# One product per batch in place of one product over a block-diagonal pair, in an attention on TensorE

### What does this kernel compute?

```python
xi = x.reshape(n, c, N)
K = jnp.einsum('oc,ncs->nos', Wk, xi) + bk[None, :, None]
Q = jnp.einsum('oc,ncs->nos', Wq, xi) + bq[None, :, None]
V = jnp.einsum('oc,ncs->nos', Wv, xi) + bv[None, :, None]
Kh = jax.nn.softmax(Kh, axis=3)      # over the tokens
Qh = jax.nn.softmax(Qh, axis=2)      # over the 8 channels of a head
ctx = jnp.einsum('nhks,nhvs->nhkv', Kh, Vh)
att = jnp.einsum('nhkv,nhks->nhvs', ctx, Qh)
rep = jnp.einsum('ov,nvs->nos', Wr, agg) + br[None, :, None]
out = rep + xi
```

### What was edited?

Each product with two diagonal blocks is made as two products of one block each, one per batch r. `queries` and `attended` use the upper and the lower 64 rows of the array (contraction over 64 partitions), and each batch writes a PSUM bank of its own, seven groups of 64 columns. `key_tokens` uses the left and the right 64 columns of the array and writes only the two diagonal blocks of its result. The order of values in PSUM changes from (group, batch) to (batch, group), so VectorE's reading of them changes, and the queries' normalisation, which has to write the old order, becomes two instructions. ScalarE copies the two diagonal blocks with two instructions, into a tile that is zeroed at the start. The bias of the queries is made at partitions 0 to 2 and 64 to 66, each step as two instructions.

```diff
--- before.py
+++ after.py
@@ -104,7 +104,7 @@
 LN_ACT = ["square"]
 CENTRE = ["sum", "mean", "centred"]
 KMX = ["max2", "max", "shift"]
-QSM = ["max", "sub", "sum", "rec", "norm"]
+QSM = ["max", "sub", "sum", "rec", "norm0", "norm"]
 KSM = ["sum", "rec"]
 SCP = ["xt0", "xt1", "z0", "z1"]
 SCA = ["xt0", "xt1", "z0", "z1", "abs", "exp", "log"]
@@ -227,8 +227,8 @@
         ph = take([128, 6, 8]); phi = take([128, 8], I32)
 
         wk = take([128, 128]); wq = take([128, 128]); wv = take([128, 128]); wrt = take([128, D]); hm = take([128, 128])
-        bk = take([128, 1]); bq = take([NPARTS, 512]); bql = take([NPARTS, 512]); bqh = take([NPARTS, 3, 512], BF16)
-        bqp = take([NPARTS, 512], BF16); one3 = take([NPARTS, 128], BF16); cin = take([D + 1, 128 + D]); cvec = take([128, D])
+        bk = take([128, 1]); bq = take([D + NPARTS, 512]); bql = take([D + NPARTS, 512]); bqh = take([D + NPARTS, 3, 512], BF16)
+        bqp = take([D + NPARTS, 512], BF16); one3 = take([D + NPARTS, 128], BF16); cin = take([D + 1, 128 + D]); cvec = take([128, D])
         xi = take([128, 2, SW]); kmx = take([128, 2, 4]); ke = take([128, S]); ksum = take([128, 2, 4])
         xit = take([P, 2, J * 128]); et = take([P, J * 128]); gt = take([128, 128]); ctm = take([128, 128]); mixn = take([128, 128])
         qmx = take([P, 2 * J * HEADS]); qs = take([P, J * 128]); qsm = take([P, 2 * J * HEADS]); qn = take([P, J * 128]); qt = take([128, S])
@@ -394,7 +394,8 @@
             load_windows(0)
             sp.dma_start(idm[:, :], ident).then_inc(s_id, 16)
             load_windows(1)
-            sp.dma_start(bq, att_bq).then_inc(s_bq, 16)
+            for r in range(2):
+                sp.dma_start(bq[D * r:D * r + NPARTS, :], att_bq).then_inc(s_bq, 16)
             for dst, src in ((wk, att_k), (wq, att_q), (wv, att_v), (wrt, att_r), (bk, att_bk), (cin, att_c), (hm, head_mask)):
                 sp.dma_start(dst, src).then_inc(s_w, 16)
             for q in range(2, B // 2):
@@ -704,11 +705,12 @@
 
                 if t:
                     pe.wait_ge(qt_act, 2 * t)
-                for n, w in enumerate((512, 384)):
-                    pe.matmul(ps[0:P, 4 + n, 0:w], one3[:, 0:P], bqp[:, 0:w], start=True, stop=False)
+                for r in range(2):
+                    pe.matmul(ps[0:P, 4 + r, 0:J * D], one3[D * r:D * r + NPARTS, 0:P], bqp[D * r:D * r + NPARTS, 0:J * D], start=True, stop=False)
                 for j in range(J):
-                    last = pe.matmul(ps[0:P, 4 + j // JA, j % JA * 128:(j % JA + 1) * 128], xi[:, t % 2, j:S:J], wq,
-                                     start=False, stop=j in (JA - 1, J - 1))
+                    for r in range(2):
+                        last = pe.matmul(ps[0:P, 4 + r, j * D:j * D + D], xi[D * r:D * r + D, t % 2, j:S:J], wq[D * r:D * r + D, D * r:D * r + D],
+                                         start=False, stop=(j == J - 1))
                 last.then_inc(q_pe, 1)
 
             def keys_turned(t):
@@ -732,13 +734,14 @@
                 pe.wait_ge(xit_act, t + 1)
                 pe.wait_ge(et_act, t + 1)
                 for j in range(J):
-                    last = pe.matmul(ps[:, 2, 0:128], xit[:, t % 2, j * 128:(j + 1) * 128], et[:, j * 128:(j + 1) * 128],
-                                     start=(j == 0), stop=(j == J - 1))
+                    for r in range(2):
+                        of = slice(j * 128 + D * r, j * 128 + D * r + D)
+                        last = pe.matmul(ps[D * r:D * r + D, 2, D * r:D * r + D], xit[:, t % 2, of], et[:, of], start=(j == 0), stop=(j == J - 1))
                 last.then_inc(g_pe, 1)
 
             def context(t):
 
-                pe.wait_ge(g_act, t + 1)
+                pe.wait_ge(g_act, 2 * t + 2)
                 pe.matmul(ps[:, 3, 0:128], wv, gt, start=True, stop=True).then_inc(ctx_pe, 1)
 
             def mixed(t):
@@ -755,14 +758,15 @@
                 if t < B // 2 - 1:
                     pe.wait_ge(xit_act, t + 2)
                 for j in range(J):
-                    last = pe.matmul(ps[0:P, 6 + j // JA, j % JA * 128:(j % JA + 1) * 128], qt[:, j * P:(j + 1) * P], mixn,
-                                     start=True, stop=True)
+                    for r in range(2):
+                        last = pe.matmul(ps[0:P, 6 + r, j * D:j * D + D], qt[D * r:D * r + D, j * P:(j + 1) * P], mixn[D * r:D * r + D, D * r:D * r + D],
+                                         start=True, stop=True)
                 last.then_inc(out_pe, 1)
 
             pe.wait_ge(s_w, 16 * 7)
             pe.wait_ge(h_set, B)
             pe.matmul(ps[:, 2, 0:D], cin[:, 0:128], cin[:, 128:128 + D], start=True, stop=True).then_inc(c_pe, 1)
-            pe.wait_ge(bq_set, 9)
+            pe.wait_ge(bq_set, 16)
             keys(0)
             tokens_turned(0)
             queries(0)
@@ -1222,7 +1226,8 @@
             def key_tokens_out(t):
 
                 act.wait_ge(g_pe, t + 1)
-                act.activation(gt, ps[:, 2, 0:128], ACT.Copy).then_inc(g_act, 1)
+                for r in range(2):
+                    act.activation(gt[D * r:D * r + D, D * r:D * r + D], ps[D * r:D * r + D, 2, D * r:D * r + D], ACT.Copy).then_inc(g_act, 1)
 
             def queries_out(t):
 
@@ -1534,6 +1539,7 @@
         def _(dve):
             dve.memset(power[:, :, :], -0.5)
             dve.memset(zero[:, :], 0.0).then_inc(tset, 1)
+            dve.memset(gt, 0.0)
             dve.memset(one3, 1.0).then_inc(bq_set, 1)
             dve.memset(mixn, 0.0).then_inc(bq_set, 1)
             dve.wait_ge(s_cw, 48)
@@ -1566,20 +1572,21 @@
             dve.wait_ge(s_ph, 11)
             dve.tensor_tensor(weff[:, :], wr[:, :], wi[:, :], ALU.subtract).then_inc(s_ph, 1)
 
-            dve.wait_ge(s_bq, 16)
+            dve.wait_ge(s_bq, 32)
             dve.wait_ge(s_id, 16)
 
-            def bias_step(ins, count):
-                ins.then_inc(bq_set, 1)
-                dve.wait_ge(bq_set, count)
-
-            bias_step(dve.tensor_copy(bqh[:, 0, :], bq), 3)
-            bias_step(dve.tensor_tensor(bql, bq, bqh[:, 0, :], ALU.subtract), 4)
-            bias_step(dve.tensor_copy(bqh[:, 1, :], bql), 5)
-            bias_step(dve.tensor_tensor(bqh[:, 2, :], bql, bqh[:, 1, :], ALU.subtract), 6)
-            bias_step(dve.tensor_scalar(bqp, bqh[:, 0, :], idm[0:NPARTS, 0:1], None, ALU.mult), 7)
-            bias_step(dve.scalar_tensor_tensor(bqp, bqh[:, 1, :], idm[0:NPARTS, 1:2], bqp, ALU.mult, ALU.add), 8)
-            bias_step(dve.scalar_tensor_tensor(bqp, bqh[:, 2, :], idm[0:NPARTS, 2:3], bqp, ALU.mult, ALU.add), 9)
+            def bias_step(step, build):
+                for r in range(2):
+                    build(slice(D * r, D * r + NPARTS), D * r).then_inc(bq_set, 1)
+                dve.wait_ge(bq_set, 2 * step + 2)
+
+            bias_step(1, lambda p, c: dve.tensor_copy(bqh[p, 0, :], bq[p, :]))
+            bias_step(2, lambda p, c: dve.tensor_tensor(bql[p, :], bq[p, :], bqh[p, 0, :], ALU.subtract))
+            bias_step(3, lambda p, c: dve.tensor_copy(bqh[p, 1, :], bql[p, :]))
+            bias_step(4, lambda p, c: dve.tensor_tensor(bqh[p, 2, :], bql[p, :], bqh[p, 1, :], ALU.subtract))
+            bias_step(5, lambda p, c: dve.tensor_scalar(bqp[p, :], bqh[p, 0, :], idm[p, c:c + 1], None, ALU.mult))
+            bias_step(6, lambda p, c: dve.scalar_tensor_tensor(bqp[p, :], bqh[p, 1, :], idm[p, c + 1:c + 2], bqp[p, :], ALU.mult, ALU.add))
+            bias_step(7, lambda p, c: dve.scalar_tensor_tensor(bqp[p, :], bqh[p, 2, :], idm[p, c + 2:c + 3], bqp[p, :], ALU.mult, ALU.add))
 
             def over_channels(ap):
                 return ap.unsqueeze(2).broadcast_to([P, J, D])
@@ -1610,9 +1617,6 @@
             def heads(ap):
                 return ap.rearrange("p (g k) -> p g k", k=DK)
 
-            def over_head(ap):
-                return ap.unsqueeze(2).broadcast_to([P, 2 * J * HEADS, DK])
-
             def key_max(t):
 
                 m = kmx[:, t % 2, :]
@@ -1623,17 +1627,23 @@
                 dve.wait_ge(kmax_vec, after("max", t, KMX))
                 dve.scalar_tensor_tensor(m[:, 3:4], m[:, 2:3], bk, bk, ALU.subtract, ALU.add).then_inc(kmax_vec, 1)
 
+            def by_batch(ap):
+                return ap.rearrange("p (b g k) -> p b g k", b=2, k=DK)
+
+            def over_batch_head(ap):
+                return ap.rearrange("p (b g) -> p b g", b=2).unsqueeze(3).broadcast_to([P, 2, J * HEADS, DK])
+
             def query_max(t):
 
-                raw = wide_ps[0:P, 4 * 512:4 * 512 + J * 128]
+                raw = ps[0:P, 4:6, 0:J * D].rearrange("p b (g k) -> p b g k", k=DK)
                 dve.wait_ge(q_pe, t + 1)
-                dve.tensor_reduce(qmx, heads(raw), AX, ALU.max).then_inc(qsm_vec, 1)
+                dve.tensor_reduce(qmx.rearrange("p (b g) -> p b g", b=2), raw, AX, ALU.max).then_inc(qsm_vec, 1)
 
             def query_sub(t):
 
-                raw = wide_ps[0:P, 4 * 512:4 * 512 + J * 128]
```

(16 more changed lines are left out.)

### Where does the old version spend its time?

How to read it: one execution, slowest core, us unless ns; L and a number is a source line. 1 busy time by engine, 2 the same in 40 slices (tenths; PEclk the granted TensorE clock), 3 DMA queues, 4 the chain that set the end, 5 groups by cost and what they waited for, 6 DMA issues and landing times. The chain is left out here.

```text
span 750.4 us, 11115 instructions
## 1 busy us (share of the span) xinstructions
PE 534.9 (71%) x3843; PEld 302.3 (40%) x3843; DVE 521.9 (70%) x772; ACT 306.5 (41%) x599; POOL 340.5 (45%) x291
## 2 busy tenths in 40 slices
PE   4995588865443069999874856776768767598886
PEld 1454477622121068888751212221223223154432
DVE  4234467776767148888874997879888999765563
ACT  0222323352121046666654743554364343266452
POOL 2023422225546700005788889557548663733300
PEclk9997688687676559999995676756577775589998
DMA  7221583000000190004213021001002000000001
GB/s 164 70 63 54 217 299 89 0 1 20 18 17 24 27 205 1 0 13 98 42 38 98 12 49 24 2 20 41 0 10 51 1 0 1 0 1 1 21 21 41
DMA packets 42967, 34.83 MB, mean 46 GB/s; under 512 B 29473, under 2 KB 37989, under 8 KB 42928
## 3 DMA queue, kind: packets, MB, share of 16 engines
q1 hardware_dynamic: 37904, 26.74, 13.7%
q0 software_dynamic: 5024, 7.59, 4.0%
HBM read 19.23 MB, written 11.07 MB: 40 GB/s over the span
## 5 line engine op out<-in xcount | busy, mean ns | idle before, releaser
L623 POOL TENSOR_TENSOR rear<-rear 128x736 f32<-128x736 f32 x64 | 113.5, 1779 | 77.7 <-PE ps L1054 52.3
L1063 PE MATMUL ps<-front,mid 96*128 96x512 bf16 (+1 forms) x256 | 78.6, 418 | 55.3 <-DVE rear L1996 46.8
L2033 DVE TENSOR_TENSOR_SCAN rear<-ps,rear 128x736 f32<-128x736 f32 x64 | 107.5, 1680 | 8.7 <-ACT ps L1468 7.5
L541 POOL DMA_INDIRECT front<-y_dram,sli x56 | 62.6, 1117 | 97.5 <-DMA y_dram<-front 82.4
L1853 DVE TENSOR_TENSOR mid<-ps,mid 128x768 f32<-128x768 f32 x80 | 72.6, 949 | 22.3 <-PE ps L903 22.3
L515 POOL DMA_INDIRECT sorted_dram<-rows,sli x56 | 55.3, 988 | 38.2 <-issue 15.8
L1468 ACT ACTIVATE ps<-ps,mid 128x736 f32<-128x736 f32 x64 | 54.2, 846 | 44.3 <-PE ps L1063 43.6
L1996 DVE TENSOR_TENSOR rear<-ps,rear 128x736 f32<-128x736 f32 x64 | 59.0, 922 | 16.6 <-PE ps L1063 11.7
L1063 PEld LDWEIGHTS ps<-front,mid 96*128 96x128 bf16 x256 | 23.5, 115 | 110.7 <-issue 83.9
L920 PE MATMUL ps<-mid 128*64 128x128 f32 x960 | 60.5, 276 | 0.0
L2057 DVE TENSOR_TENSOR front<-front,ps 128x736 f32<-128x736 f32 x32 | 29.5, 921 | 37.6 <-PE ps L1130 28.8
(11 more groups left out here) (313 smaller groups left out, 1096.5 us busy)
## 6 DMA issues: line engine op xcount, KB each, us to landing
rear<-in_tree SPq DMA_DIRECT2D x1, 6144.0 KB, 20.4
front<-rear SPq DMA_DIRECT2D x36, 92.0 KB, 2.1
sorted_dram<-rear POOLq DMA_DIRECT2D x1, 3280.0 KB, 13.1
front<-sorted_dram SPq DMA_DIRECT2D x3, 984.0 KB, 10.7
mid<-in_x SPq DMA_DIRECT2D x8, 187.5 KB, 4.1
mid<-in_x SPq DMA_DIRECT2D x8, 187.2 KB, 4.2
xi_dram<-xn SPq DMA_DIRECT2D x8, 183.8 KB, 2.1
front<-xi_dram SPq DMA_DIRECT2D x8, 183.8 KB, 3.1
```

The source lines that it names most:

```text
L541: pool.indirect_dma_start(out=yg[:, i, :], out_offset=None, in_=y_dram[0:TILE * STORE_AT[i // SPAN + 1], :], in_offset=bass.IndirectOffset ...
L623: pool.tensor_tensor(hc[:, n % 4, :], hs[:, n % 2, :], crep[:, n // 8 % 2, :], ALU.mult).then_inc(hc_pool, 1)
L1063: last = pe.matmul(wide_ps[:, base + lo:base + hi], sel, stk[q % 2][:, lane // 4, k * SW + lo:k * SW + hi], start=True, stop=True)
L2033: dve.tensor_tensor_scan(hs[:, n % 2, :], decay(n), xdb[:, n % 2, :], 0.0, ALU.mult, ALU.add).then_inc(scan_vec, 1)
```

### How long did it take before?

| | us |
|---|---|
| median of 3 runs | 753.17 |
| the three runs | 755.09, 753.17, 750.55 |
| the profiled execution's own time | 752.3 |
| its span | 750.4 |
| TensorE busy | 534.9 (71%) |
| VectorE busy | 521.9 (70%) |
| ScalarE busy | 306.5 (41%) |
| GpSimd busy | 340.5 (45%) |

### What happened to the run time?

New time over old: 1.0047, so close to no change.

The changed kernel takes 757.12 us (median of 8 runs, 755.34 to 758.93). The kernel before takes 753.78 us in 8 runs beside it (748.31 to 757.51). The ratio is 1.0047, with a 95% interval of 1.0027 to 1.0067, so it is slower by 2 to 5 us. The profiled execution of after took 758.02 us with a span of 756.2 us, against 752.3 and 750.4 us before.

What follows compares the result with a forecast made beforehand. The attention's serial loop was taken to bound, from VectorE's queries' softmax through TensorE and back. Savings on key tokens, bias and last attended product, less extra instructions, summed to -2.2 us; forecast 751.5 us, range 747.5 to 757.5.

Steps and rivals of the forecast that it cites:

- the direct step: Queries' product in the attention: strided loads bind, loads of the two row halves overlap, so halving changes nothing, 0 us.
- The strongest other way: Queries: strided loads of the row halves don't overlap, 5.7 instead of 2.9 us, giving 758.5 us; no separate chance.
- The bias product: Product ahead of the queries in the attention: loses at most 0.3 us twice, -0.5 us.
- The key tokens: Key tokens' loads and products in the attention, 1.73 us: about -0.3 us a pair, -1 us in all.
- The last attended product: Attended product after t = 3, at clock 0.50 in 3.29 us: overlapping halves save an exposed 1.5 us.
- The extra instructions: Queries' normalisation and key tokens' copy in the attention, each made in two: +0.5 us and +0.3 us.
- The normalisation in two: Queries' normalisation on VectorE: two of about 0.62 us for one of 1.09, +0.15 us four times, +0.5.
- ScalarE's copy of the key tokens in two: Key tokens' copy in the attention, made as two instructions: +0.15 us twice, +0.3 us.

Runs made afterwards that it cites:

- run 40: Attention loop made 40 times instead of 4, the stages behind left out: 801.60 us with the attention of the kernel before, 815.72 us with the whole change.

### Why was the prediction wrong?

**The step that failed: every product that the change doesn't touch was taken to keep its clock.** The forecast summed what the changed products save and what extra instructions cost, and came to 2.2 us less (751.0 us from 753.17; the forecast said 751.5). The main cause of the outcome, as far as the runs show it, is TensorE's lower granted clock at untouched products: the mean fell from 0.783 to 0.771 over the whole kernel. In the second turn of the attention VectorE waits for the queries, and these wait for the keys. There the keys' product, untouched, took 2.71 us at a clock of 0.50 instead of 1.43 us at 1.00, more than the 0.69 us that the key tokens gave in that turn. In the tree of experts behind the attention eight untouched products took 3.02 instead of 1.60 us. The forecast had -0.7 us for the attention up to its last normalisation; it became 0.8 us longer, and 1.2 us in a second pair of traces, of kernels cut after the tree's last scatter.

**That the change lowers the clock is shown.** With the attention run 40 times and the rest left out the granted clock fell from 0.80 to 0.68 with the change, and the time rose from 801.6 to 815.7 us. The keys took 2.66 instead of 1.71 us a turn. With five full products a turn added that nothing reads, the clock rose to 0.73 and the keys took 2.26 us. But the turn stayed at 18.31 us, since in this loop nothing waits for the keys: with key_tokens and attended alone per batch the keys took 2.63 us a turn and the 40 turns only 2.1 us more, and with the queries alone 1.65 us and 10.8 us more. What lengthened the turn there by 0.46 us is half the clock (0.21 us, in the context product and in the turning of the keys) and half the instructions made in two (0.24 us). The third turn of the kernel itself, which hardly waits for the queries, fits this: it got 0.56 us longer where the copy, the context product (0.49 to 0.79 us) and the normalisation make 0.54 us, and 0.23 us in the second pair, where the context product stayed at 0.49 us and the other two make 0.24 us.

**The busy time and the clock.** The Trainium skill, "TensorE: Matmul & The Clock Gate", Part 1, says that the gate sets the clock by how busy TensorE has been recently. The busy time summed over a long stretch doesn't tell the two loops apart: 566.2 against 560.9 us of 680 us, at a granted clock of 0.79 against 0.66. Which property of the halved products lowers the clock, the part of the array that they use or how their work lies in time, was not separated.

**The queries: the direct step was right.** The forecast was that the strided loads bind, that those of the two row halves overlap, and that nothing changes. 28 half loads took 2.93 us, as 14 whole ones took 2.94 us. The Trainium skill, "TensorEngine Tiling (Array Packing)", Key Properties, says that different tiles can execute loads and products in parallel; the trace agrees: 28 loads of 282 ns lie within 2.74 us. The strongest other way, loads in series at 5.7 us, did not occur. But with the queries alone per batch 40 turns took 10.8 us more, at a clock of 0.74 instead of 0.80. Of 0.35 us a turn in its trace 0.23 us are the context product, untouched, whose two instructions took 491 instead of 363 ns each. The bias product ahead of the queries gave 0.19 us (0.58 to 0.39), near the 0.25 us of the sum.

**The key tokens: forecast too small, and then given back.** They were forecast to give 0.3 us a pair and gave 0.7 us (1.74 to 1.03 us). The first turn kept it and got 0.6 and 0.3 us shorter in the two pairs of traces. In the second the keys took back 1.3 us, and that turn got 0.8 and 1.3 us longer. In the third VectorE waits for the queries 0.6 us alone, so little of the gain could count there.

**The last attended product: right in size by luck, and not kept.** The forecast was that overlapping halves take 1.5 us off a product that runs at a clock of 0.50. At 0.50 they took 0.55 us off (3.29 to 2.74 us, in each of the three earlier turns). The last one gave 1.8 us (3.29 to 1.51) because it ran at 1.00. The stretch from VectorE's last softmax sum to the first scatter of sorted rows got 2.7 us shorter; eight untouched products of the tree in it, behind the attended one, took 1.49 us at 1.00 instead of 2.81 us at 0.53. Between that scatter and the fifteenth 2.3 us went again, as the tree's products there ran at the lower clock. Both steps are in two pairs of traces (2.7 and 2.3 us, 2.7 and 2.5 us).

**The extra instructions: one overrated, one right but counted too seldom.** The normalisation in two took 1.16 instead of 1.09 us, not 0.15 us more. ScalarE's copy of the key tokens in two took 0.45 instead of 0.28 us, which is the 0.15 us forecast; but it was counted in two turns, and in the loop of 40 turns it is on the path in every one.

**What stays open.** The kernels cut after the last scatter differ by 1.4 us in their medians, with ranges that overlap (269.8 to 272.0 and 269.2 to 273.0 us). The whole kernels differ by 3.3 us in theirs, with 2 to 5 us by the interval, so some 2 us are not settled. The mean clock doesn't fall behind the scatter: worked out from the means of the whole and of the cut kernels it is 0.79 there in both. In the traces the attention starts 1 to 2 us later (65.25 and 65.40 against 64.25 and 63.41 us). A kernel whose bias is made as before had it at 64.93 us and one with the fuller bias at 64.60 us, so the bias isn't shown to be the cause. Behind the last scatter the changed kernel took 4.4 us more in its one trace, against a trace of before that was faster than its median, and that stretch was not tried alone.

### What carries over to other kernels?

Where TensorE's granted clock moves between its two levels during a stage, a change that makes full products as halves is to be costed with the neighbours' clock open: read which long, untouched products on the path ran at 1.00 before, and what they take at 0.50. Then ask for each whether its turn waits for it: the same keys cost 1.3 us in one turn here and nothing in the loop of 40. And note the clock at which a changed product ran in either trace before its gain is put down to the change. Halving products that are bound by their loads gave nothing here and lowered the clock all the same. When a loop's gain is tenths of a microsecond a turn and the runs spread over several, run the loop forty times: it separated 0.05, 0.27 and 0.35 us a turn, where three whole kernels did not.

### What did the runs show of the hardware that was not expected?

- TensorE busy for 83% and 82% of a stretch was granted 0.79 and 0.66 of full speed. The slower one runs half-width and half-height products in place of full ones, in overlapping pairs.
- The strided load of 105 columns lasts 282 ns for 64 partitions and 286 ns for 128, and 28 of the former take 2.74 us, 14 of the latter 2.75 us.
- Five full products a turn that nothing reads raised the granted clock from 0.68 to 0.73 and shortened the keys' product from 101.1 to 85.9 us over 38 turns, without a gain for the loop, whose turn does not wait for the keys.
- 28 overlapping half-height products took 2.74 us at a granted clock of 0.50, against 3.29 us for 14 full ones there. At 1.00 the 28 took 1.51 us.
